# Moving two elementwise steps of a feed-forward block between ScalarE, VectorE and GpSimd

### What is the reference?

```python
# attention layer on 128 graphs of 64 nodes, D = 384, D_FF = 1536, 8 heads, float32
x = _rmsnorm(x + attn_out, alpha1, gamma1)
ff = jax.nn.silu(x @ w1 + b1) @ w2 + b2
x = _rmsnorm(x + ff, alpha2, gamma2)
...
# around both layers, and behind the attention layer a two-layer graph network
x = _layernorm(x + _L0_gnn_ref(x, adj, ...), axis=-1)
x = _layernorm(x + _L1_gnn_ref(x, adj, ...), axis=-1)
```

### What was edited?

ScalarE makes half itself, as an Identity activation from PSUM with scale 0.5 and the bias, and makes tanh from PSUM by a second activation with the same scale and bias. VectorE keeps gate and takes the remainder h_lo over from GpSimd; in the program of VectorE gate c stands where half c stood, and h_lo of chunk c-1 at the end of the turn of chunk c. TensorE now waits for tanh, where it waited for half, before it overwrites a hidden bank.

```diff
--- before.py
+++ after.py
@@ -232,7 +232,6 @@
         x1T_left = sig("x1T_left")
         h_ready = sig("h_ready", FC)
         h_tanh = sig("h_tanh", FC)
-        h_half = sig("h_half", FC)
         h_gate = sig("h_gate", FC)
         h_rounded = sig("h_rounded", FC)
         h_left = sig("h_left", FC)
@@ -430,7 +429,7 @@
                     pe.wait_ge(w_left, PIECES_FIRST + PIECES_LATE)
                     pe.wait_ge(x1T_rounded.sem, x1T_rounded.upto(f))
                     pe.wait_ge(x1T_left.sem, x1T_left.upto(f))
-                pe.wait_ge(h_half.sem, h_half.upto(f, c - 2))
+                pe.wait_ge(h_tanh.sem, h_tanh.upto(f, c - 2))
                 product(hidden[:, c % 2, 0:STEP],
                         (lambda k: w1_hi[:, k, c * P:(c + 1) * P], lambda k: w1_lo[:, k, c * P:(c + 1) * P]),
                         (lambda k: x1T_hi[:, k, :], lambda k: x1T_lo[:, k, :]), range(KC)).then_inc(h_ready.sem, 1)
@@ -563,9 +562,12 @@
                     .then_inc(x1T_rounded.sem, 1)
 
             def tanh_chunk(f, c):
-                act.wait_ge(h_half.sem, h_half.upto(f, c))
+                act.wait_ge(h_ready.sem, h_ready.upto(f, c))
                 act.wait_ge(h_gate.sem, h_gate.upto(f, c - 2))
-                act.activation(tanh[:, c % 2, :], half[:, c % 2, :], ACT.Tanh).then_inc(h_tanh.sem, 1)
+                act.activation(half[:, c % 2, :], hidden[:, c % 2, 0:STEP], ACT.Identity,
+                               bias=col[:, C_B1 + c:C_B1 + c + 1], scale=0.5)
+                act.activation(tanh[:, c % 2, :], hidden[:, c % 2, 0:STEP], ACT.Tanh,
+                               bias=col[:, C_B1 + c:C_B1 + c + 1], scale=0.5).then_inc(h_tanh.sem, 1)
 
             def round_chunk(f, c):
                 act.wait_ge(h_gate.sem, h_gate.upto(f, c))
@@ -624,7 +626,7 @@
         @block.vector
         def _(dve):
             for s in (xT_left, q_dve, k_copied, v_copied, s_biased, s_peak, s_shift, s_share, pT_dve,
-                      c_dve, c_left, o_added, x1_scaled, x1T_left, h_half, h_gate, y_added, z_scaled,
+                      c_dve, c_left, o_added, x1_scaled, x1T_left, h_gate, h_left, y_added, z_scaled,
                       z_done, z_stats, z_moments):
                 dve.sem_inc(s.sem, s.whole)
             dve.memset(bias[:, :, :], FAR).then_inc(consts, 1)
@@ -734,18 +736,18 @@
                     .then_inc(x1T_left.sem, 1)
 
 
-            def half_chunk(f, c):
-                dve.wait_ge(h_ready.sem, h_ready.upto(f, c))
-                dve.wait_ge(h_gate.sem, h_gate.upto(f, c - 2))
-                dve.tensor_scalar(half[:, c % 2, :], hidden[:, c % 2, 0:STEP], 0.5, col[:, C_B1 + c:C_B1 + c + 1],
-                                  ALU.mult, ALU.add).then_inc(h_half.sem, 1)
-
             def gate_chunk(f, c):
                 dve.wait_ge(h_tanh.sem, h_tanh.upto(f, c))
                 dve.wait_ge(h_rounded.sem, h_rounded.upto(f, c - 2))
                 dve.wait_ge(h_left.sem, h_left.upto(f, c - 2))
                 dve.scalar_tensor_tensor(out=gate[:, c % 2, :], in0=tanh[:, c % 2, :], scalar=1.0,
                                          in1=half[:, c % 2, :], op0=ALU.add, op1=ALU.mult).then_inc(h_gate.sem, 1)
+
+            def left_chunk(f, c):
+                dve.wait_ge(h_rounded.sem, h_rounded.upto(f, c))
+                dve.wait_ge(h_used.sem, h_used.upto(f, c - DEPTH))
+                dve.tensor_tensor(h_lo[:, c % DEPTH, :], gate[:, c % 2, :], h_hi[:, c % DEPTH, :].bitcast(F32), ALU.subtract)\
+                    .then_inc(h_left.sem, 1)
 
             def add_down(f, t):
                 dve.wait_ge(h_used.sem, h_used.upto(f))
@@ -795,9 +797,7 @@
                     softmax_peak(a, 0, 1)
                 for c in range(FC):
                     if f is not None:
-                        half_chunk(f, c)
-                        if c:
-                            gate_chunk(f, c - 1)
+                        gate_chunk(f, c)
                     elif a is not None:
                         left_late(c)
                     if a is not None:
@@ -819,8 +819,10 @@
                         last_sum(e, (c - 3) // 2)
                     if n is not None and c == 9:
                         left_xT(n)
-                if f is not None:
-                    gate_chunk(f, FC - 1)
+                    if f is not None and c:
+                        left_chunk(f, c - 1)
+                if f is not None:
+                    left_chunk(f, FC - 1)
                 if a is not None:
                     copy_heads(a, 1)
                 if f is not None:
@@ -831,7 +833,7 @@
 
         @block.gpsimd
         def _(pool):
-            for s in (p_scaled, rms1, x1_done, h_left, rms2, z_offset,
+            for s in (p_scaled, rms1, x1_done, rms2, z_offset,
                       res2_started, x_gamma_done, res1_started):
                 pool.sem_inc(s.sem, s.whole)
             pool.wait_ge(row_in, 16)
@@ -883,12 +885,6 @@
                 pool.tensor_tensor(res1[:, :, :], x_in[:, :, :], row[:, R_BO, None, :].broadcast_to([P, TILES, D]), ALU.add)\
                     .then_inc(res1_started.sem, 1)
 
-            def left_chunk(f, c):
-                pool.wait_ge(h_rounded.sem, h_rounded.upto(f, c))
-                pool.wait_ge(h_used.sem, h_used.upto(f, c - DEPTH))
-                pool.tensor_tensor(h_lo[:, c % DEPTH, :], gate[:, c % 2, :], h_hi[:, c % DEPTH, :].bitcast(F32), ALU.subtract)\
-                    .then_inc(h_left.sem, 1)
-
             def scale_probs(a, t):
                 pool.wait_ge(s_share.sem, s_share.upto(a, t))
                 pool.tensor_tensor(prob[:, t, :, :], prob[:, t, :, :],
@@ -901,8 +897,6 @@
                     for t in range(TILES):
                         finish_x1(f, t)
                 for c in range(FC):
-                    if f is not None:
-                        left_chunk(f, c)
                     if a is not None:
                         if c == 4:
                             scale_probs(a, 0)
```

### What did one profiled run look like?

How to read it: one execution, slowest core, us unless ns; L and a number is a source line. 1 busy time by engine, 2 the same in 40 slices (tenths; PEclk the granted TensorE clock), 3 DMA queues, 4 the chain that set the end, 5 groups by cost and what they waited for, 6 DMA issues and landing times. The chain is left out here.

```text
span 2763.3 us, 58456 instructions
## 1 busy us (share of the span) xinstructions
PE 2515.2 (91%) x17280; PEld 2392.5 (87%) x17280; DVE 2129.5 (77%) x4290; ACT 1316.0 (48%) x3644; POOL 1478.8 (54%) x1764
## 2 busy tenths in 40 slices
PE   5999999999999999999999998699999999999996
PEld 5988888888888988888888887599999999999995
DVE  6777777777777777777777776588888888888886
ACT  4454455454455445445445444344544444444443
POOL 0454455455445445445545544366666666666665
PEclk8999999999999999999999999899999999999998
DMA  4010001001000000000100101101111111111111
GB/s 148 15 31 28 19 19 34 25 19 32 27 19 31 28 19 31 28 19 20 36 22 19 32 21 65 60 28 45 49 38 43 40 49 38 46 46 41 40 44 41
DMA packets 95043, 99.18 MB, mean 36 GB/s; under 512 B 34592, under 2 KB 91168, under 8 KB 94752
## 3 DMA queue, kind: packets, MB, share of 16 engines
q1 hardware_dynamic: 95008, 98.76, 11.7%
HBM read 70.41 MB, written 25.17 MB: 35 GB/s over the span
## 5 line engine op out<-in xcount | busy, mean ns | idle before, releaser
L889 POOL TENSOR_TENSOR h_lo<-gate,h_hi 128x256 fp32r<-128x256 f32 x384 | 309.9, 811 | 493.2 <-ACT h_hi L573 490.6
L1140 PE MATMUL g_banks<-g_w_hi,g_hT_hi 128*128 128x384 f32 x1152 | 398.2, 346 | 3.3 <-issue 3.3
L1140 PE MATMUL g_banks<-g_w_lo,g_hT_hi 128*128 128x384 f32 x1152 | 389.9, 338 | 0.0
L1140 PE MATMUL g_banks<-g_w_hi,g_hT_lo 128*128 128x384 f32 x1152 | 389.5, 338 | 0.0
L1449 POOL TENSOR_TENSOR g_side_lo<-g_side,g_side_hi 128x384 fp32r<-128x384 f32 x256 | 259.9, 1036 | 176.8 <-ACT g_side_hi L1236 176.8
L339 PE MATMUL hidden<-x1T_hi,w_hi 128*128 128x256 f32 x1152 | 336.3, 292 | 7.4 <-DVE half L740 2.1
L445 PE MATMUL y<-w_hi,h_hi 128*128 128x384 f32 x768 | 269.0, 350 | 70.4 <-POOL h_lo L889 70.2
L339 PE MATMUL hidden<-x1T_hi,w_lo 128*128 128x256 f32 x1152 | 324.4, 282 | 0.0
L339 PE MATMUL hidden<-x1T_lo,w_hi 128*128 128x256 f32 x1152 | 323.6, 281 | 0.0
L747 DVE SCALAR_TENSOR_TENSOR gate<-tanh,half 128x256 f32<-128x256 f32 x384 | 309.8, 807 | 1.4
L568 ACT ACTIVATE tanh<-half 128x256 f32<-128x256 f32 x384 | 156.9, 409 | 311.2 <-DVE half L740 311.2
(11 more groups left out here) (146 smaller groups left out, 7098.2 us busy)
## 6 DMA issues: line engine op xcount, KB each, us to landing
xT_in<-in_xT SPq DMA_DIRECT2D x32, 384.0 KB, 3.2
x_in<-in_x SPq DMA_DIRECT2D x32, 384.0 KB, 3.3
mid<-normed SPq DMA_DIRECT2D x32, 384.0 KB, 3.6
g_m_in<-mid SPq DMA_DIRECT2D x32, 384.0 KB, 3.3
g_m_res<-mid SPq DMA_DIRECT2D x32, 384.0 KB, 3.2
out<-g_result SPq DMA_DIRECT2D x32, 384.0 KB, 2.5
scratch<-in_weights SPq DMA_DIRECT2D x15, 384.0 KB, 5.9
g_near<-in_adj SPq DMA_DIRECT2D x128, 32.0 KB, 2.1
```

The lines of the kernel that those rows point to most:

```text
L889: pool.tensor_tensor(h_lo[:, c % DEPTH, :], gate[:, c % 2, :], h_hi[:, c % DEPTH, :].bitcast(F32), ALU.subtract)\
L1140: mm = pe.matmul(banks[:, 3 + n % 3, 0:D], x[:, k, t * P:(t + 1) * P], w[:, r + k, :], start=(q == 0), stop=(q == len(terms) - 1))
```

### How fast was the old version?

| | |
|---|---|
| median of 3 runs | 2766.75 us (2766.58 to 2770.53) |
| span of the profiled execution | 2763.3 us |
| TensorE busy (PE) | 2515.2 us, 91% |
| VectorE busy (DVE) | 2129.5 us, 77% |
| ScalarE busy (ACT) | 1316.0 us, 48% |
| GpSimd busy (POOL) | 1478.8 us, 54% |
| VectorE gate, 384 of them | 309.8 us, mean 807 ns |
| GpSimd h_lo, 384 of them | 309.9 us, mean 811 ns |
| VectorE half, 384 of them | 184.7 us, mean 481 ns |
| ScalarE tanh, 384 of them | 156.9 us, mean 409 ns |

### What did the forecast say?

TensorE was taken to set the pace in the attention block, 32 passes. Terms 0.5 + 3.4 + 1.6 + 1.0 - 2.7 = 3.8 us, taken as 2.2 us a pass, 70 us in all: 2836 us, range 2730 to 2885.

### What happened to the run time?

The edit cost 3.2% of the run time.

| | before | after |
|---|---|---|
| median | 2766.66 us (4 runs, 2764.96 to 2770.53) | 2858.57 us (4 runs, 2847.18 to 2862.49) |
| span of the profiled execution | 2763.3 us | 2845.2 us |
| VectorE busy | 2129.5 us, 77% | 2073.0 us, 73% |
| ScalarE busy | 1316.0 us, 48% | 1470.0 us, 52% |
| GpSimd busy | 1478.8 us, 54% | 1177.8 us, 41% |

The kernel is slower: the ratio to before is 1.0324, 95% interval 1.0301 to 1.0347. VectorE and GpSimd are both less busy than before, and together with ScalarE they do the same work in less busy time. What grew is the time in which TensorE waits.

The account below looks back on a forecast made before the run.

Parts of the forecast that it names:

- The waits that the change removes: TensorE's waits on GpSimd's queue, 2.24 us for h_lo and 0.43 us for scaled probabilities: up to 2.7 us a pass can go.
- VectorE and GpSimd exclude one another: A VectorE operation on two SBUF tensors waits until GpSimd's is over (a gate: 1.94 us, alone 0.41); h_lo now too.
- The three places where h_lo comes late: h_lo late for TensorE at the second product (3.4 us), chunk 3 (1.6 us) and the first scaling (1.0 us).
- the chain with the two additions: VectorE's turns between GpSimd's scaling and two residual additions, about 7.5 us, reach the second product some 3.4 us late.
- the norm of an older step at chunk 3: On VectorE at chunk 3, h_lo 2 stands behind a norm of 2.1 us, late by about 1.6 us.
- the first scaling: GpSimd's first scaling of a pass costs perhaps 1 us more.
- the first chunks: ScalarE, 48% busy, gets one activation a chunk more and keeps up but for about 0.5 us at the pass's first chunks.
- The step from 3.8 to 2.2 us a pass: TensorE's later chunks absorb part of the summed 3.8 us, so 2.2 us a pass was taken.
- The strongest way to the other side: Turns with GpSimd leave h_lo in time, 2.7 us of waits go, about 1.4 us a pass won, 2722 us; faster: 0.27.

### Why was the prediction right in its direction, and where its sizes missed?

The forecast was 2836 us, slower, in a range of 2730 to 2885 us; the kernel took 2858.57 us against 2766.66 us.

**Main cause.** The loss comes from the move of h_lo, the remainder of a hidden chunk, to VectorE. In VectorE's program it stands behind other work, and, having both inputs in SBUF, it must take turns with GpSimd's operations. TensorE's waits for h_lo rose from 51.5 to 107.0 us in 1200 us, and its longest, 2.43 us a pass, comes from two residual additions of GpSimd (about 1.85 us each) that alternate with the remainder of x and h_lo of chunk 8. With h_lo alone moved to VectorE the kernel took 2907 us; with half alone moved to ScalarE 2720 us; with the whole change and only those two additions put off until the last h_lo was done, 2741 us. The kernel before took 2777.5 us beside these three. So the move of half to ScalarE gains 2.1%, the move of h_lo costs more than that, and its largest single part is the collision with the two additions. The other two waits for h_lo in a pass, 1.15 and 0.96 us, come in the main from its place behind a norm of an older step: with h_lo directly behind gate 0.38 and 0.26 us were left there, and the kernel took 2774 us. What both together would give was not measured.

**The waits that the change removes.** The prediction took out 2.7 us a pass: TensorE's waits for h_lo and for the scaled probabilities, both from GpSimd's queue. Both are gone from the list of waits. Right. Only the pass before was a little longer than the 52.2 us given: 52.83 us, from one remainder of x1 to the next, as 1200 us hold 22.7 passes and not 23.

**VectorE and GpSimd exclude one another.** The prediction read this from one gate that began during a GpSimd operation and ended just behind it, 1.94 us instead of 0.41 us, and from that said that h_lo would have to queue for turns too. Right, and shown: with GpSimd's additions moved away, and nothing changed on VectorE, the remainder of x fell from 2.07 to 0.96 us and h_lo 8 from 2.02 to 0.42 us. The Trainium skill, "SBUF — State Buffer", section "SBUF: two separate sides", says that a VectorE instruction with two SBUF inputs and a GpSimd instruction that reads SBUF hold a port pair as an exclusive lock, and that the one that comes second is blocked until the first is over. The trace agrees: h_lo began at 821.44 us, inside an addition that ended at 823.18 us, and ended at 823.46 us. The prediction counted VectorE's instructions and found their number the same, but the change took away one that does not wait for GpSimd and put in one that does. In the kernel before, inside GpSimd's scaling (837.92 to 840.63 us), half, which reads PSUM, kept its 0.48 us (the mean of all 384 was 0.481 us), and the gate behind it, which reads SBUF twice, took 1.73 us:

```profile
838.79 0.48 DVE L740 TENSOR_SCALAR half<-hidden,col 128x256 f32<-128x256 f32 x1
839.18 1.73 DVE L747 SCALAR_TENSOR_TENSOR gate<-tanh,half 128x256 f32<-128x256 f32 x1
```

**The three places where h_lo comes late.** The three places were right, two of them sized too large, and the third close for a reason that is only partly the one given. Behind the chain with the two additions 3.4 us was forecast and 2.43 us came. That chain was to hold turns for h_lo 7, gate 9, the remainder of x and h_lo 8; but h_lo 7 came ahead of the scaling and took 0.37 us, gate 9 took 0.58 us, and only the other two waited for a whole operation of GpSimd. Behind the norm of an older step at chunk 3 the forecast was 1.6 us, and 1.15 us came. Behind the first scaling it was 1.0 us, and 0.96 us came. But a second norm of 2.1 us, which the prediction did not name, also stood ahead of that h_lo (chunk 4). With h_lo ahead of this norm the scaling still held it up, to 2.12 us, and TensorE waited only 0.26 us. So the near match of this term is in part luck. At the first chunks 0.5 us was forecast; TensorE waited 0.17 us for tanh and 0.42 us for the first h_lo, but that h_lo had cost 0.49 us before as well, so only about 0.1 us was new. The terms as measured are 2.43 + 1.15 + 0.96 + 0.1 = 4.6 us, less 2.2 us of the removed waits beside that first one (2.7 - 0.5): 2.4 us. A wait of 0.24 us a pass for ScalarE's copy of the transposed probabilities went too, which no term held. The pass grew by 2.12 us (52.83 to 54.95).

**The step from 3.8 to 2.2 us a pass.** The prediction summed 3.8 us and took 2.2 us, with the reason that later chunks absorb part. This was not worked out from any row. 2.2 us is close to the 2.12 us measured, but because the terms were too large: the measured waits sum to nearly what the pass grew by, so there was little for later chunks to absorb. That the forecast of growth comes so near is luck. The sum as written would have given 2766.75 + 32 x 3.8 = 2888 us, beyond its own range.

**TensorE's clock, which the prediction left out.** In 11 of 30 passes the granted clock fell to 0.50 (1.2 GHz) for about 3 us around the end of the 2.43 us wait (from 0.5 us before it to 1.4 us behind it), and the pass lasted 56.1 to 56.6 us instead of 54.95 us. In the profiled execution that is about 11 x 1.4 = 15 us of the 82 us that the span grew, and the waits, 2.12 us in each of 32 passes, are about 68 us; this is an estimate, as the first and the last pass differ. No pass before was longer than 53.3 us, and none was beyond 52.1 us once the additions were put off, which took away the wait of 2.43 us. Each of these counts is from one traced execution. The Trainium skill, "TensorE: Matmul & The Clock Gate", section "What's actually happening", says that the array's clock has two states, 1.2 and 2.4 GHz, set by how busy the engine has been. The trace agrees: in one pass TensorE waited 2.42 us until 492.73 us, the granted clock was 0.50 from 494 to 497 us, and it was 1.00 again at 498 us. The runs after spread by 15 us (2847 to 2862 us) with mean granted clocks of 0.976 to 0.970, the longer with the lower; that more passes fell there is likely, but only one execution after has a trace.

**ScalarE.** It was said to keep up but for the first chunks. Right: it is 52% busy, and TensorE waits for tanh 0.17 us a pass.

**The strongest way to the other side** was put at 1.4 us a pass won, 2722 us, if h_lo were in time. That did not come about. The equal figure of another kernel, half moved and h_lo left on GpSimd, with 51.4 us a pass against 52.83 us before, is no proof of it. There gates still took up to 2.12 us against GpSimd's operations, and one of 1.95 us stood ahead of a copy for which TensorE waited 1.5 us a pass.

### What carries over to other kernels?

Before an operation moves between VectorE and GpSimd, see whether it reads two tensors from SBUF, and list which long GpSimd operations fall into the same stretch: an instruction of 0.4 us lasted 2.0 us here when it had to wait its turn, and the lower busy shares on both engines said nothing of it. A change made of two moves should be priced, and tried, move by move: here one gained 2.1% and the other turned it into a loss of 3.2%. When a queue is relieved, look at what then runs earlier in it; putting off two GpSimd operations that nobody awaited turned the same change from 3.2% slower into 1.4% faster.

### What did the runs show of the hardware that was not expected?

- VectorE and GpSimd hand over in turn where both wait: addition to 820.70 us, remainder of x to 821.52 us, addition to 823.18 us, h_lo to 823.46 us. With h_lo directly behind gate there were three such turns in a row, VectorE operations of 1.49, 2.07 and 2.61 us.
- A single wait of 2.43 us in a pass in which TensorE is else nearly always busy was enough for the granted clock to fall to 0.50 in 11 of 30 passes, at about 1.4 us each. In the four kernels whose longest wait in a usual pass was 0.8 to 1.5 us (before; h_lo directly behind gate; the additions put off; half alone moved) no pass was of the longer kind. With h_lo alone on VectorE, where the longest wait was 2.43 us too, 23 of 30 passes were of the longer kind (57.4 to 57.8 us; 56.0 to 56.2 us in six others). What decides in which passes the clock falls is not shown.
